# Routing in the latent attention spread over more turns and moved ahead of the softmax-sum steps of VectorE and GpSimd

## The diff under test

Each turn's piece is moved or cut as follows.

- Rows are normalized in two parts: 12 elements (EARLY) in turns 13 and 14, and 4 more in turns 17 and 18. The statistics' helper functions get bounds for that.
- The four groups of transposes come in turns 15, 16, 17 and 19, one in each, all in PSUM bank 5; the logits of a group follow in the next turn. Before, three groups came in turn 18 and one in turn 19.
- Picking and ranking stay in turns 20 and 21. In VectorE's program they, and the normalizing, now stand ahead of the turn's reciprocal and not at its end. The experts' weights (a new function, cut out of the picking) and the tiles' experts come in turn 22.
- The scatters, three a turn from turn 22 as before, stand ahead of the wait for the reciprocal and the multiply in GpSimd's program.
- ScalarE's square root for the routing stands at the end of its turn and comes twice.
- The loop covers turns 2 to 11, and four more turns are written out.

```diff
...
@@ -664,6 +663,11 @@
...
+def weigh_experts(nc, m, r, half, link):
+    gate = m.gate[:, 4 + r.layer:5 + r.layer]
     link(nc.vector.scalar_tensor_tensor(r.work[:, :], r.top[:, 0, :], 1e-9 if r.layer == 0 else 0.0, r.top[:, 1, :], ALU.add, ALU.add))
...
@@ -1618,8 +1623,11 @@
...
         PREP = 3 * H3 // 4 + 1
-        ROUTE = HBATCH + 1
-        SCATTER = ROUTE + 5
+        EARLY = HBATCH - GB
+        ROUTE, LATE = EARLY + 1, HBATCH + 1
+        TRANSPOSE_STEPS = (ROUTE + 2, ROUTE + 3, ROUTE + 4, LATE + 2)
+        RANK = LATE + 3
+        SCATTER = RANK + 2
         PER_STEP = 3
...
@@ -1647,17 +1655,17 @@
...
                         nc.gpsimd.tensor_tensor(kept[:, par, 1, :], kn[:, par, 1, :], rows[:, 3, :], ALU.add).then_inc(s["kept"], 1)
-                        wait(pool, s["recip_ready"], b + 1)
-                        ev = e[:, par, :, :]
-                        nc.gpsimd.tensor_tensor(ev, ev, recip[:, par, :].unsqueeze(2).to_broadcast([S, H3, KV]), ALU.mult).then_inc(s["probs_ready"], 1)
                     if isinstance(b, int) and b >= SCATTER:
...
+                    if middle:
+                        wait(pool, s["recip_ready"], b + 1)
+                        ev = e[:, par, :, :]
+                        nc.gpsimd.tensor_tensor(ev, ev, recip[:, par, :].unsqueeze(2).to_broadcast([S, H3, KV]), ALU.mult).then_inc(s["probs_ready"], 1)
                 assert (B + 1 - SCATTER) * PER_STEP >= 2 * HBATCH
-                pipeline(pool, step, looped=HBATCH)
+                pipeline(pool, step, looped=EARLY)
...
@@ -1679,20 +1687,16 @@
...
                     nxt = 1 - par
-                    if isinstance(b, int) and b == ROUTE:
-                        act.wait_ge(s["route_var"], 1)
-                        nc.scalar.activation(m.sd[:, 0:HBATCH], m.var[:, 0:HBATCH], ACT.Sqrt, bias=m.eps[:, 0:1]).then_inc(s["route_sd"], 1)
-                        preload(nc, m, ACT.Exp)
                     if front:
...
                         nc.scalar.copy(kvt[:, nxt, :], m.psum[:, 7, 0:KV]).then_inc(s["kvt_ready"], 1)
-                    if isinstance(b, int) and b in (ROUTE + 1, ROUTE + 2):
-                        for g in range(0, 3) if b == ROUTE + 1 else range(3, 4):
-                            act.wait_ge(s["route_xt_in_psum"], g + 1)
-                            nc.scalar.copy(r.xts[:, g * GT:(g + 1) * GT], m.psum[:, 4 + g % 3, :]).then_inc(s["route_xts"], 1)
-                    if isinstance(b, int) and b == ROUTE + 3:
-                        act.wait_ge(s["route_logits"], 1)
+                    if isinstance(b, int) and b in TRANSPOSE_STEPS:
+                        g = TRANSPOSE_STEPS.index(b)
+                        act.wait_ge(s["route_xt_in_psum"], g + 1)
+                        nc.scalar.copy(r.xts[:, g * GT:(g + 1) * GT], m.psum[:, 5, :]).then_inc(s["route_xts"], 1)
+                    if isinstance(b, int) and b == RANK:
+                        act.wait_ge(s["route_logits"], PGROUPS)
                         nc.scalar.activation(r.probs[:, 0, :, :], m.psum[:, 7, 384:384 + HBATCH * E0].rearrange("p (b e) -> p b e", e=E0), ACT.Exp,
...
@@ -1716,8 +1720,13 @@
...
-                pipeline(act, step, looped=HBATCH)
+                    if isinstance(b, int) and b in (ROUTE, LATE):
+                        lo, hi = (0, EARLY) if b == ROUTE else (EARLY, HBATCH)
+                        act.wait_ge(s["route_var"], 1 if b == ROUTE else 2)
+                        nc.scalar.activation(m.sd[:, lo:hi], m.var[:, lo:hi], ACT.Sqrt, bias=m.eps[:, 0:1]).then_inc(s["route_sd"], 1)
+                        preload(nc, m, ACT.Exp)
+                pipeline(act, step, looped=EARLY)
                 preload(nc, m, ACT.Sqrt)
...
@@ -1789,13 +1798,16 @@
...
                     nxt = 1 - par
-                    routing = b - ROUTE if isinstance(b, int) else None
-                    if routing == 0:
+                    at = b if isinstance(b, int) else None
+                    if at == ROUTE:
                         dve.wait_ge(s["route_moments"], 1)
-                        variance_of_x(nc, m, dve, s["route_parts"], s["route_var"], HBATCH)
+                        variance_of_x(nc, m, dve, s["route_parts"], s["route_var"], 0, EARLY)
+                    if at == LATE:
+                        dve.wait_ge(s["route_moments"], 2)
+                        variance_of_x(nc, m, dve, s["route_parts"], s["route_var"], EARLY, HBATCH, 1)
                     if middle:
                         middle_one(b, par)
-                    if routing == 4:
+                    if at == RANK + 1:
                         dve.wait_ge(s["route_counted"], 1)
...
@@ -1806,6 +1818,21 @@
...
                         nc.vector.tensor_copy(ptl[:, 512:1024], m.psum[:, 6, :]).then_inc(s["pt_read_dve"], 1)
+                    if at in (ROUTE + 1, LATE + 1):
+                        lo, hi = (0, EARLY) if at == ROUTE + 1 else (EARLY, HBATCH)
+                        rstd_of_x(nc, m, dve, s["route_sd"], s["route_rstd"], s["route_shift"], lo, hi, 0 if lo == 0 else 1)
+                        for n in range(lo, hi):
+                            ins = nc.vector.tensor_scalar(r.xn[:, n, :], m.x[:, n, :], m.rstd[:, n:n + 1], m.shift[:, n:n + 1], ALU.mult, ALU.add)
+                        ins.then_inc(s["route_xn"], 1)
+                    if at == RANK:
+                        dve.wait_ge(s["route_exp"], 1)
+                        pick_experts(nc, m, r, 0, link, s["route_picked"])
+                    if at == RANK + 1:
+                        dve.wait_ge(s["route_counts_read"], 2)
+                        place_in_slots(nc, m, r, 0, link, s["route_ranked"])
+                    if at == RANK + 2:
+                        weigh_experts(nc, m, r, 0, link)
+                        expert_of_tiles(nc, m, r, 0, link, s["route_known"])
                     if middle:
...
@@ -1825,23 +1852,11 @@
...
                         moved = nc.vector.bn_stats(m.moments[:, b - 1, :], m.x[:, b - 1, :])
-                        if routing == -1:
+                        if at in (ROUTE - 1, LATE - 1):
                             moved.then_inc(s["route_moments"], 1)
-                    if routing == 0:
-                        rstd_of_x(nc, m, dve, s["route_sd"], s["route_rstd"], s["route_shift"], HBATCH)
-                        for n in range(HBATCH):
-                            ins = nc.vector.tensor_scalar(r.xn[:, n, :], m.x[:, n, :], m.rstd[:, n:n + 1], m.shift[:, n:n + 1], ALU.mult, ALU.add)
-                        ins.then_inc(s["route_xn"], 1)
-                    if routing == 3:
-                        dve.wait_ge(s["route_exp"], 1)
-                        pick_experts(nc, m, r, 0, link, s["route_picked"])
-                    if routing == 4:
-                        dve.wait_ge(s["route_counts_read"], 2)
-                        place_in_slots(nc, m, r, 0, link, s["route_ranked"])
-                        expert_of_tiles(nc, m, r, 0, link, s["route_known"])
                 normalize(0, 0)
-                pipeline(dve, full, looped=HBATCH)
+                pipeline(dve, full, looped=EARLY)
...
@@ -1873,7 +1888,7 @@
...
                     for t in range(GB):
-                        mm = nc.tensor.transpose(m.psum[:, 4 + g % 3, t * S:(t + 1) * S], r.xn[:, g * GB + t, :], m.ident[:, :])
+                        mm = nc.tensor.transpose(m.psum[:, 5, t * S:(t + 1) * S], r.xn[:, g * GB + t, :], m.ident[:, :])
                     mm.then_inc(s["route_xt_in_psum"], 1)
...
@@ -1896,27 +1911,17 @@
...
                         wait(pe, s["x_done"], b - 1)
-                        if routing == 2:
-                            for g in range(3):
-                                pe.wait_ge(s["route_xts"], g + 1)
-                                route_logits(g)
-                        if routing == 3:
-                            pe.wait_ge(s["route_xts"], 4)
-                            route_logits(3).then_inc(s["route_logits"], 1)
+                        if at is not None and at - 1 in TRANSPOSE_STEPS:
+                            g = TRANSPOSE_STEPS.index(at - 1)
+                            pe.wait_ge(s["route_xts"], g + 1)
+                            route_logits(g).then_inc(s["route_logits"], 1)
                         nc.tensor.transpose(m.psum[:, 7, 0:KC], kv[0:KC, nxt, 0, :], m.ident[0:KC, 0:KC])
                         nc.tensor.transpose(m.psum[:, 7, KC:KV], kv[:, nxt, 1, :], m.ident[:, :]).then_inc(s["kvt_in_psum"], 1)
-                    if routing == 1:
-                        pe.wait_ge(s["route_xn"], 1)
+                    if at in TRANSPOSE_STEPS:
+                        pe.wait_ge(s["route_xn"], 1 if at < TRANSPOSE_STEPS[3] else 2)
                         wait(pe, s["c_ready"], (b - 1) * 2)
-                        wait(pe, s["pt_read_dve"], (b - 1) * 2)
-                        for g in range(3):
-                            route_transposes(g)
-                        pe.wait_ge(s["route_xts"], 3)
```

(33 more changed lines are left out.)

## What the kernel has to compute

```python
def _L3_xattn_ref(x, latents, ...):          # 8 heads of 128
    xn, ln = _layernorm(x, ...), _layernorm(latents, ...)
    q = ln @ Wq + bq
    k, v = split(concatenate([xn, ln], axis=1) @ Wkv + bkv)   # 77 + 128 keys
    attn = softmax(einsum('bhid,bhjd->bhij', q * DH ** (-0.5), k))
    return heads_joined(einsum('bhij,bhjd->bhid', attn, v)) @ Wo + bo
...
def _L3_ffn_ref(x, Wg, ...):                 # 8 experts, 2 a row
    gates = sigmoid(x @ Wg)
    vals, idx = top_k(gates, 2)
    vals = vals / vals.sum(axis=-1, keepdims=True)
    ...
x = x + tanh(g_xattn[3]) * _L3_xattn_ref(ctx_1024, _layernorm(x), ...)
x = x + tanh(g_ffn[3]) * _L3_ffn_ref(_layernorm(x), ...)
```

## The kernel as it stood

| what | value |
|---|---|
| median of 3 runs | 1887.48 us (1886.98 to 1888.99) |
| time of the profiled execution | 1885.29 us |
| its span | 1883.5 us |
| TensorE matmul (PE) busy | 1531.2 us, 81% |
| TensorE weight load (PEld) busy | 1195.1 us, 63% |
| VectorE (DVE) busy | 1080.1 us, 57% |
| GpSimd (POOL) busy | 783.3 us, 42% |
| ScalarE (ACT) busy | 676.0 us, 36% |

### Its profile

How to read it: one execution, slowest core, us unless ns; L and a number is a source line. 1 busy time by engine, 2 the same in 40 slices (tenths; PEclk the granted TensorE clock), 3 DMA queues, 4 the chain that set the end, 5 groups by cost and what they waited for, 6 DMA issues and landing times. The chain is left out here.

```text
span 1883.5 us, 32647 instructions
## 1 busy us (share of the span) xinstructions
PE 1531.2 (81%) x10543; PEld 1195.1 (63%) x10543; DVE 1080.1 (57%) x2413; ACT 676.0 (36%) x1661; POOL 783.3 (42%) x1037
## 2 busy tenths in 40 slices
PE   2999983699906685988887887799998788959997
PEld 1777762699905554666664444688777666648874
DVE  2677764123436977677776888355555644444555
ACT  2555541233304332444443333344454333421221
POOL 1444434703363343444443333255443356624335
PEclk9999985799955598999998999899999899969999
DMA  9000001777610000000000000000000000038863
GB/s 273 24 0 0 0 1 44 224 219 231 184 50 1 1 1 1 1 0 0 0 0 1 0 0 1 1 1 0 0 0 1 1 14 13 18 105 242 231 170 86
DMA packets 90854, 100.65 MB, mean 53 GB/s; under 512 B 11156, under 2 KB 73804, under 8 KB 90125
## 3 DMA queue, kind: packets, MB, share of 16 engines
q1 hardware_dynamic: 53490, 69.07, 12.0%
q0 software_dynamic: 8192, 16.79, 3.3%
q10 hardware_dynamic: 29083, 13.66, 2.5%
HBM read 70.92 MB, written 28.57 MB: 53 GB/s over the span
## 5 line engine op out<-in xcount | busy, mean ns | idle before, releaser
L399 POOL TENSOR_TENSOR exp_scores<-exp_scores,softmax_recip 128x308 f32<-128x308 f32 x256 | 181.9, 743 | 250.6 <-DVE softmax_recip L510 250.6
L805 POOL DMA_INDIRECT gathered_rows_ffn<-sorted_y,slot_ffn x128 | 121.0, 945 | 213.2 <-DMA sorted_y<-expert_rows_ffn 144.0
L1003 PE MATMUL psum<-sorted_transposed_ffn,tile_weights_ffn 128*128 128x256 f32 x736 | 182.6, 392 | 2.6 <-DVE sorted_transposed_ffn L911 2.5
L528 PE MATMUL psum<-identity,exp_scores 128*77 128x128 f32 x1024 | 157.1, 288 | 29.1 <-POOL exp_scores L399 26.4
L1652 POOL TENSOR_TENSOR exp_scores_xattn<-exp_scores_xattn,softmax_recip_xattn 128x1640 f32<-128x1640 f32 x32 | 93.6, 2924 | 202.0 <-DVE softmax_recip_xattn L1812 202.0
L528 PEld LDWEIGHTS psum<-identity,exp_scores 128*77 128x77 f32 x1024 | 117.2, 151 | 57.9 <-POOL exp_scores L399 44.9
L1003 PEld LDWEIGHTS psum<-sorted_transposed_ffn,tile_weights_ffn 128*128 128x128 f32 x736 | 134.7, 193 | 27.5 <-DVE sorted_transposed_ffn L911 12.5
L414 ACT COPY probs_transposed<-psum 77x512 f32<-77x512 f32 x192 | 112.4, 585 | 110.1 <-PE psum L528 107.8
L1012 PE MATMUL psum<-tile_weights_ffn,hidden_ffn 128*128 128x128 f32 x1104 | 138.1, 275 | 0.0
L599 PE MATMUL psum<-probs_transposed,v_padded 77*32 77x128 f32 x2048 | 129.0, 275 | 6.8 <-ACT probs_transposed L414 6.7
L794 POOL DMA_INDIRECT sorted_x<-xn_ffn,slot_ffn x96 | 92.4, 962 | 96.9 <-DVE slot_ffn L691 68.2
(11 more groups left out here) (333 smaller groups left out, 3323.7 us busy)
## 6 DMA issues: line engine op xcount, KB each, us to landing
tile_weights_ffn<-in_L_ffn_packed_dram SPq DMA_DIRECT2D x46, 512.0 KB, 3.5
tile_weights_ffn<-in_L_ffn_packed_dram SPq DMA_DIRECT2D x46, 384.0 KB, 3.3
sorted_rows_ffn<-sorted_x SPq DMA_DIRECT2D x92, 128.0 KB, 4.0
sorted_y<-expert_rows_ffn ACTq DMA_DIRECT2D x92, 128.0 KB, 3.4
sorted_x<-zeros SPq DMA_DIRECT2D x4, 1472.0 KB, 13.9
x_residual<-in_x_dram SPq DMA_DIRECT2D x4, 512.0 KB, 11.9
sorted_x<-xn_ffn,slot_ffn POOLq DMA_INDIRECT x128, 2.2
gathered_rows_ffn<-sorted_y,slot_ffn POOLq DMA_INDIRECT x128, 3.1
```

Source lines behind the costliest of these rows:

```text
L399: nc.gpsimd.tensor_tensor(e[:, par, heads, :], e[:, par, heads, :], rec.to_broadcast([S, HG, KC]), ALU.mult).then_inc(s["probs_ready"], 1)
L528: last = nc.tensor.transpose(m.psum[0:KC, 4 + g % 2, h * S:(h + 1) * S], e[:, nxt, g * HG + h, :], m.ident[:, :])
L805: nc.gpsimd.indirect_dma_start(yg[:, n % 4, k, :], None, m.sorted_y[half][:, :], bass.IndirectOffsetOnAxis(slot[:, half, k, b:b + 1], 0)). ...
L1003: mm = nc.tensor.matmul(m.psum[:, 2 * (n % 2) + half, c * TILE:(c + 1) * TILE], w[:, n % DEPTH, at:at + 128], xst[:, n % 2, :], start=True ...
```

## On the chip

New time over old: 0.9771, so faster.

| | before | after |
|---|---|---|
| median | 1887.36 us (8 runs, 1885.26 to 1890.16) | 1844.40 us (8 runs, 1842.05 to 1847.31) |
| ratio to before | | 0.9771 (95% interval 0.9761 to 0.9782) |
| profiled execution | 1885.29 us | 1846.30 us |
| its span | 1883.5 us | 1844.0 us |

The profiled executions differ by only 39.0 us, since that of before was 2.1 us under its median and that of after 1.9 us over.

The account below looks back on a forecast made before the run. TensorE sets the pace, held by a ring through ScalarE's exponentials, VectorE's query additions and GpSimd. Of 45 us excess (22 scatters, 23 routing), 14 us stay: 31 us gained, 1857 us, range 1847 to 1870 us.

Parts of the forecast that it names:

- 22 us off the turns with scatters: Turns 23 to 31: about 22 us of the 45.3 us excess falls there; nearly all of it should go.
- TensorE's wait for the keys: Turns 23 to 31: TensorE waits for keys normalized behind three scatters, which take 3.75 us after GpSimd's multiply.
- picking and ranking off the end of the turn: Routing turns 17 to 22, other 23 us: picking takes VectorE 5.3 us behind a finished turn, straight on the ring.
- 14 us of the routing: What stays of the 45 us after the change, leaving 31 us gained.
- four groups of transposes, copies and logits: Four groups of transposes and copies, each now in a turn of its own: estimated 5 us left.
- picking and ranking, 1.4 each: Moved ahead of VectorE's reciprocal, picking and ranking each leave about 1.4 us.
- counts: The routing's counts: estimated 3 us left.
- normalizing and variances: The routing's normalizing and variances: estimated 1.5 us left.
- scatters that don't fit: Scatters moved ahead of GpSimd's multiply, where it idles 5.59 us: 2 us left where they don't fit.
- 1.15 us of slack: VectorE's query addition behind the reciprocal waits another 1.15 us for TensorE, counted as slack against the reciprocal's lateness.
- the 2.5 us forecast: Moved ahead of VectorE's reciprocal, picking and ranking each make it about 2.5 us late.
- The excess: Turn 17's multiply to turn 31's: 217.8 us for 14 turns, 45.3 us more than 14 x 12.32.

## Looking back

### Why the prediction's direction was right and its size too small

**The main cause.** An undisturbed turn of the latent attention takes 12.24 us, of which TensorE's matmuls fill 12.03 us, and the routing made TensorE wait. Long routing pieces at the end of VectorE's turn delayed the next turn's maxima and copies of transposed probabilities; three scatters behind GpSimd's multiply delayed the normalization of the next keys by 3.75 us. Ahead of the softmax-sum steps (the reciprocal, and the multiply that waits for it) the scatters and a good part of VectorE's pieces lie in time in which their engine only waited. Over turns 13 to 32 TensorE's time without matmuls fell from 33.6 to 7.8 us, and its matmuls from 254.2 to 239.7 us, as the granted clock rose from 0.95 to 1.00: 40.3 us. Moving the scatters alone in the kernel before gained 19.0 us; putting them back in the changed kernel cost 21.4 us; putting VectorE's pieces back to the end of their turns cost 13.8 us; spreading the pieces over more turns is left with 10.9 us, the difference of two of these runs and not a run of its own.

**Right: the scatters.** The prediction read 22 us off the turns with scatters and gave nearly all of it back. Counted by the multiplies, from that of turn 22 to that of turn 31, the time fell by 22.5 us (132.6 to 110.1); from the end of turn 22 to that of turn 32 it fell by 19.5 us (137.5 to 118.1), and by 19.6 us with this edit alone. Turns 23 to 30 now take 12.23 to 12.37 us. The mechanism that the prediction named, TensorE's wait for the keys, covers only a part: of the 19.5 us, 12.4 us are time without matmuls and 7.1 us are matmuls that run faster at the higher clock. The prediction says nothing of the clock; it came out right here because its 22 us were read off whole turns, which hold both.

**Right: picking and ranking off the end of the turn.** That VectorE's pieces lay on the path there is shown by the run that put them all back, 13.8 us slower.

**Wrong: what stays behind.** The prediction left 14 us of the routing on the path. Against 12.24 us a turn, turns 13 to 22 hold 129.4 - 122.4 = 7.0 us more. By term, in the trace of after:

| term | forecast | measured |
|---|---|---|
| four groups of transposes, copies and logits | 5 | 5.0: each group adds 0.43 us of transposes and 0.81 us of logits to TensorE's timeline (turns 15 to 20), and no wait for the copies |
| picking and ranking, 1.4 each | 2.8 | 1.6 together with the counts: turns 20 to 22 are 2.4 us over, less the 0.8 us of the last logits |
| counts | 3 | within those 1.6 |
| normalizing and variances | 1.5 | 0.4: what turns 13 to 19 are over beyond the transposes and logits in them |
| scatters that don't fit | 2 | 0: in turn 23, 2.26 us of idle time are left |

The step that failed is the price of a late VectorE: picking, ranking and counts were put at 5.8 us and cost 1.6 us. The forecast took the reciprocal's lateness beyond 1.15 us of slack (VectorE's idle time ahead of the query addition that follows it) as lost one for one, 1.4 us each for picking and for ranking. Two rows of after, ScalarE's last exponential step of turns 20 and 21, show how late it was, with VectorE's reciprocal of turn 21:

```profile
1462.67 0.25 ACT L1715 ACTIVATION_READ_ACCUMULATOR exp_scores_xattn<-psum,scaled_negated_max_xattn 128x1 f32 x1
...
1476.51 0.25 ACT L1715 ACTIVATION_READ_ACCUMULATOR exp_scores_xattn<-psum,scaled_negated_max_xattn 128x1 f32 x1
...
1477.90 0.20 DVE L1839 RECIPROCAL softmax_recip_xattn<-softmax_sum_xattn 128x8 f32<-128x8 f32 x1
```

Picking made the reciprocal 2.2 us late (1465.14 against 1462.92), near the 2.5 us forecast, but TensorE had the output projection to work on and started the scores without a wait; it lost 0.83 us on the keys behind GpSimd's late multiply. Ranking made it only 1.1 us late (1477.90 against 1476.76), within the forecast's own slack, and cost TensorE no wait that the trace shows.

The prediction gives no row for its 3 us for the counts. The wait beside the counting in before is the 2.46 us that TensorE stood in turn 21 for the batch totals, and that was not the counting. VectorE still had the maxima to do behind the picking, and copied the totals only after them:

```profile
1481.50 1.01 DVE L1777 TENSOR_REDUCE negated_max_xattn<-psum 128x4 f32<-128x820 f32 x1
...
1483.95 0.28 DVE L1801 COPY batch_totals_ffn<-psum 128x128 f32<-128x128 f32 x1
```

After, the same matmuls wait 0.24 us.

**A smaller miss: what goes away.** The excess, the time that the turns took beyond undisturbed ones, was put at 45.3 us, from turn 17's multiply to turn 31's, over a mean turn of 12.32 us. From the end of turn 12 to that of turn 32 it was 47.3 us: 27.2 in turns 18 to 22 and 0.7 in turns 13 to 17 over the 12.24 us of a turn that is written out, and 19.4 in turns 23 to 32 over the 118.1 us that they take after. With 7.0 us left, that makes the 40.3 us of the traces. So of the 12 us by which the forecast gain of 31 us fell short, 7.3 are terms left behind that were priced too high and 2.0 are this excess. The last 2.7 us, up to the 43.0 us of the medians, lie in how the two profiled executions stand to their medians; no cause in the kernel is shown for them.

### What to carry to other kernels

In an engine's in-order program, side work belongs ahead of the wait on which the engine idles anyway, not directly ahead of the piece that the engine setting the pace needs next: here 3.75 us of scatters a turn cost 19 to 21 us over eleven turns behind the multiply, and no wait that the trace shows ahead of it. Before pricing what is left of such a move, ask what the engine that sets the pace does in the meantime: a reciprocal 2.2 us late cost TensorE no wait for the scores while it had other work queued. And a wait seen beside a routing step may be another engine's lateness, not that step's price.

### What the runs showed of the hardware

Some of TensorE's short waits cost it time twice, as a wait and as a lower clock behind it; others did not. Two turns of the kernel before with the same wait of 2.24 us for the keys, in TensorE's timeline:

```profile
1531.87 0.26 PE L1906 MATMUL psum<-identity,kv_xattn 77*128 77x77 f32 x1 [2.24 <-issue]
1531.97 0.28 PE L1907 MATMUL psum<-identity,kv_xattn 128*128 128x128 f32 x1
1532.08 1.98 PE L1939 MATMUL psum<-identity,exp_scores_xattn 128*77 128x128 f32 x16
...
1546.54 0.26 PE L1906 MATMUL psum<-identity,kv_xattn 77*128 77x77 f32 x1 [2.24 <-issue]
1546.63 0.27 PE L1907 MATMUL psum<-identity,kv_xattn 128*128 128x128 f32 x1
1546.75 3.40 PE L1939 MATMUL psum<-identity,exp_scores_xattn 128*77 128x128 f32 x16
```

The same 16 transposes take 1.98 us in one turn and 3.40 us in the other, whose granted clock is 0.89 over the turn and 0.56 from 1546.5 to 1550.2 us, where the transposes run. By stretch, the granted clock is 1.00 from 1534 to 1538 us, where a pair of the value matmuls takes 1.02 us, and 0.50, the level of 1.2 GHz, from 1487 to 1491 us, behind the waits of turn 21, where a pair takes 1.91 us. The Trainium skill, "TensorE: Matmul & The Clock Gate", section "What's actually happening", says that the clock is throttled by default and that activity releases it; the mean granted clock of 1.00 over turns 13 to 32 of after, where no wait is longer than 0.83 us, and that of 0.50 behind the waits of 3.07 and 2.46 us in turn 21 of before agree. That the throttled state is the default is not shown by these rows.

GpSimd held VectorE up in the turns with a late multiply. GpSimd and VectorE of after, turn 20:

```profile
1465.42 2.92 POOL L1666 TENSOR_TENSOR exp_scores_xattn<-exp_scores_xattn,softmax_recip_xattn 128x1640 f32<-128x1640 f32 x1 [8.96 <-DVE softmax_recip_xattn L1839]
...
1466.41 2.01 DVE L1775 TENSOR_SCALAR kv_before_beta_xattn<-context_rows,context_rstd_xattn,context_shift_xattn 77x128 f32<-77x128 f32 x1
```

This small normalization takes 0.43 us in turn 23 and 2.01 us here. It ends at 1468.42, just behind the multiply's 1468.34; in turn 21 it takes 1.53 us and ends 0.07 us behind the multiply. The Trainium skill, "SBUF — State Buffer", section "Who interferes with whom", says that VectorE and GpSimd share a pair of ports under an exclusive lock: a VectorE instruction in a 2-port mode, which a tensor_scalar can enter if its operands allow it, and a GpSimd instruction exclude each other, and the later of the two waits for the whole of the earlier. The two ends agree with that; which mode the normalization ran in is not in the trace. GpSimd itself started its next work 0.16 us behind its multiply, as in other turns, so it lost nothing. VectorE lost about 1.6 us in turn 20 and had no idle time from there until it had copied the batch totals, so the 0.24 us for which TensorE waited for those may come from this; no run tests it.
